# A graph network on one core: edge terms eight groups ahead, kept in a ring in SBUF

### What does this kernel compute?

```python
h = relu(layernorm(x)); h = h @ enc_w + enc_b; h_list = [h]
for l in range(3):
    e = edge_attr @ edge_w[l] + edge_b[l]                        # 16 -> 128 per edge
    msg = relu(h_list[l][src] + e)                               # gather of rows by src
    agg = segment_sum(msg, dst, num_segments=n_nodes)
    z = (1.0 + eps[l]) * h_list[l] + agg
    z = relu(z @ mlp_w1[l] + mlp_b1[l]) @ mlp_w2[l] + mlp_b2[l]
    h_list.append(relu(z))
out = x + concatenate(h_list, axis=1) @ out_w + out_b
```

### Which lines change?

Edge terms are made eight groups ahead in four banks, across the borders of loop bodies and layers. ScalarE copies each into one of eight slots of a new SBUF ring, `terms`. VectorE adds from there. One-hots are made four groups at a time; the window sums of four groups share a bank and one semaphore step, and their four windows are added in one go. GpSimd waits for the sums once in four groups. The output bias is added from SBUF and not from a PSUM copy. Node work moves to other places between the groups, and SyncE issues the stores of node rows and of the output there.

```diff
-NE_PS = 3
+NE_PS = 4
 NA_PS = 2
-NHOT = 4
+AHEAD = 8
+KEPT = 5
+NTERM = 8
+BATCH = 4
+NHOT = 2 * BATCH
...
+        terms = sb("terms", [P, NTERM, TG, D])
...
         @block.sync
...
+                        sp.wait_ge(rows_ready, i + (l * NU + 1 + N0))
+                        sp.dma_start(h_units[(l + 1) % 2][:, bass.ds(i, 1), :],
+                                     h_n[:, :, :].rearrange("p t d -> p (t d)").unsqueeze(1)).then_inc(stored, 16)
...
+                for half in range(2):
+                    if l < L - 1:
+                        sp.wait_ge(e_done, NFULL * RING + l * NG + half * HB + HB + S0)
+                        load_attr(0, half)
+                    store_unit(NFULL * 2 + half)
...
         @block.gpsimd
...
-                    if l or group >= RING:
-                        g.wait_ge(agg_done, l * NG + group + 1 + S0 - RING)
+                    if (l or group >= RING) and group % BATCH == 0:
+                        g.wait_ge(agg_done, l * NQ + (group - RING) // BATCH + 1 + S0)
...
         @block.scalar
...
+            def keep_terms(l, b, k):
+                tiles = real_tiles(b, k)
+                act.wait_ge(e_done, b * RING + (l * NG + k + 1 + S0))
+                nc.scalar.copy(terms[0:EP, k % NTERM, 0:tiles, :],
+                               e_ps[k % NE_PS][0:EP, 0:tiles * D].rearrange("p (t d) -> p t d", d=D))\
+                  .then_inc(placed, 1)
...
                         nc.scalar.activation(part, part, ACT.Relu).then_inc(relued, 1)
-                        if kk in (2, 3, 5)[:3 if l < L - 1 else 2] and groups - half * HB >= HB:
+                        if k + KEPT < RING:
+                            keep_terms(l, b, k + KEPT)
+                        elif not isinstance(b, int):
+                            keep_terms(l, b + 1, k + KEPT - RING)
+                        elif l < L - 1:
+                            keep_terms(l + 1, 0, k + KEPT - RING)
+                        if kk in (3, 5):
...
         @block.tensor
...
+                def sums(b, k):
+                    batch, i = k // BATCH, k % BATCH
+                    if i == 0:
+                        pe.wait_ge(hot_made, b * (RING // BATCH) + (l * NQ + batch + 1 + S0))
+                    pe.wait_ge(relued, b * RING + (l * NG + k + 1))
+                    last = window_sums(agg_ps[batch % NA_PS][:, i * WIN:(i + 1) * WIN], k, k % NHOT, real_tiles(b, k))
+                    if i == BATCH - 1:
+                        last.then_inc(agg_done, 1)
...
+                        if k < AHEAD:
+                            e_terms(l, b, k + AHEAD)
+                        elif not isinstance(b, int):
+                            e_terms(l, b + 1, k - AHEAD)
+                        elif l < L - 1:
+                            e_terms(l + 1, 0, k - AHEAD)
+                        sums(b, k)
+                        if kk in (2, 4, 6):
                             with pe.If(unit > 0):
...
         @block.vector
...
-                v.tensor_tensor(acc, outb_ps.rearrange("p (t d) -> p t d", d=D), acc, ALU.add)\
+                v.tensor_tensor(acc, outb[:, :].unsqueeze(1).broadcast_to([P, UT, D]), acc, ALU.add)\
...
-                        one_hot(k % NHOT, iota_ps, b * RING + k, tiles)
-                        if k >= 2:
-                            accumulate(k - 2)
-                        dve.wait_ge(e_done, first_group + (k + 1 + S0))
-                        dve.wait_ge(gathered[k], (b + (l * uses_of_slot(k) + 1)) * (16 * TG))
-                        add_terms(k, e_ps[k % NE_PS], tiles).then_inc(summed, 1)
...
+                def one_hots(b, batch):
+                    for k in range(batch * BATCH, (batch + 1) * BATCH):
+                        last = one_hot(k % NHOT, iota_ps[batch % NA_PS], b * RING + k, real_tiles(b, k))
+                    last.then_inc(hot_made, 1)
+
+                def add_group(b, k):
+                    tiles = real_tiles(b, k)
+                    dve.wait_ge(placed, b * RING + (l * NG + k + 1 + S0))
+                    dve.wait_ge(gathered[k], (b + (l * uses_of_slot(k) + 1)) * (16 * TG))
+                    part = rows[0:EP, k, 0:tiles, :]
+                    v.tensor_tensor(part, terms[0:EP, k % NTERM, 0:tiles, :], part, ALU.add).then_inc(summed, 1)
...
+                def accumulate(b, batch):
+                    at = [dve.snap(bases[k], min_val=0, max_val=NP)
+                          for k in range(batch * BATCH, (batch + 1) * BATCH)]
+                    dve.wait_ge(agg_done, b * (RING // BATCH) + (l * NQ + batch + 1 + S0))
+                    for base, k in zip(at, range(batch * BATCH, (batch + 1) * BATCH)):
+                        dve.wait_ge(added, b * RING + (l * NG + k + S0))
+                        i = k % BATCH
+                        add_window(base, agg_ps[batch % NA_PS][:, i * WIN:(i + 1) * WIN]).then_inc(added, 1)
...
+                for half in range(2):
+                    load_bases(NFULL, half)
+                    for batch in range(2 * half, 2 * half + 2):
+                        if batch < 3:
+                            add_groups(NFULL, batch + 1, 0, 3)
+                        if batch == 3:
+                            take_unit(NFULL * 2 + 1)
+                        accumulate(NFULL, batch)
...
```

More of the change, by code:

```diff
@@ L45, in gnn_kernel @@
     NBU = NG // HB
+    NQ = NG // BATCH
     L = w1.shape[0]
+    assert REST == RING and NG % (2 * BATCH) == 0 and RING == 2 * AHEAD and AHEAD == HB == 2 * BATCH
     HC = w1.shape[2] // D
@@ L305, in _, with load_attr @@
                     sp.dma_start(outb[:, :], out_b.partition_broadcast(P)).then_inc(s_par, 16)
+            def load_attr(body, half):
+                sp.dma_start(attr[half][0:KA - 1, :], ea_t[:, bass.ds((body * 2 + half) * (HB * EP), HB * EP)])\
+                  .then_inc(attr_in[half], 16)
+            load_attr(0, 0)
             sp.dma_start(dst_n, dst_g.rearrange("c (g e) -> c g e", g=GR)).then_inc(s_dst, 16)
@@ L314, in far_pass, with store, store_unit @@
                         sp.dma_start(far_idx[0:EP, :], src_t[:, bass.ds(g * TG, TG)]).then_inc(f_idx, 16)
[L315 to L324, removed]
+                        sp.dma_start(far_attr[0:KA - 1, :], ea_t[:, bass.ds(g * EP, EP)]).then_inc(f_attr, 16)
+                def store(i):
+                    if l < L - 1:
+                        sp.wait_ge(rows_ready, i + (l * NU + 1 + N0))
+                        sp.dma_start(h_units[(l + 1) % 2][:, bass.ds(i, 1), :],
+                                     h_n[:, :, :].rearrange("p t d -> p (t d)").unsqueeze(1)).then_inc(stored, 16)
+                    else:
+                        sp.wait_ge(o_added, i + (l * NU + 1 + N0))
+                        sp.dma_start(out[:, bass.ds(i * (UT * D), UT * D)].rearrange("p (t d) -> p t d", d=D),
+                                     out_acc[:, bass.ds(i * UT, UT), :]).then_inc(s_out, 16)
+                def store_unit(hb):
+                    unit = load_unit(sp, hb)
+                    with sp.If(unit > 0):
+                        store(unit_before(unit))
+                with nc.Fori(1, NFULL + 1, engines=(mybir.EngineType.SP,), hint_back_edge=True) as c:
                     for half in range(2):
@@ L327, in _ @@
                         load_attr(c, half)
[L328 to L335, removed]
+                        store_unit(c * 2 + (half - 2))
+                for half in range(2):
+                    if l < L - 1:
+                        sp.wait_ge(e_done, NFULL * RING + l * NG + half * HB + HB + S0)
+                        load_attr(0, half)
+                    store_unit(NFULL * 2 + half)
+                first = load_left(sp)
+                far_passes(sp, n_far, far_pass)
+                nodes_left(sp, first, store)
+                if l < L - 1:
+                    sp.wait_ge(rows_ready, ND + l * NU + (1 + N0))
+                    sp.dma_start(h_last[(l + 1) % 2], h_n[:, 0:LAST, :].rearrange("p t d -> p (t d)"))\
+                      .then_inc(stored, 16)
             sp.wait_ge(o_added, L * NU + N0)
@@ L383, in far_pass @@
                         for j in range(TG):
-                            gather(l, rows[0:EP, 0, j, :], far_idx[0:EP, j:j + 1]).then_inc(f_rows, 16)
+                            gather(l, rows[0:EP, RING - 1, j, :], far_idx[0:EP, j:j + 1]).then_inc(f_rows, 16)
                         g.wait_ge(f_rows, 16 * TG)
@@ L489, in far_pass @@
                     take(act, f_sum, 1)
-                    nc.scalar.activation(rows[0:EP, 0, :, :], rows[0:EP, 0, :, :], ACT.Relu).then_inc(f_msg, 1)
+                    nc.scalar.activation(rows[0:EP, RING - 1, :, :], rows[0:EP, RING - 1, :, :], ACT.Relu)\
+                      .then_inc(f_msg, 1)
             n_far = load_extra(act)
@@ L531, in node_body, with edge_body @@
                     relu_h(i)
[L532 to L536, removed]
+                def edge_body(b):
+                    for k in range(RING):
```

(87 more changed lines are left out.)

93 lines of the change are left out of this document (33 added, 60 removed).

### What did one profiled run look like?

How to read it: one execution, slowest core, us unless ns; L and a number is a source line. 1 busy time by engine, 2 the same in 40 slices (tenths; PEclk the granted TensorE clock), 3 DMA queues, 4 the chain that set the end, 5 groups by cost and what they waited for, 6 DMA issues and landing times.

```text
span 6321.4 us, 56283 instructions
## 1 busy us (share of the span) xinstructions
PE 4826.4 (76%) x14396; PEld 2999.9 (47%) x14397; DVE 1637.9 (26%) x4168; ACT 996.7 (16%) x1597; POOL 4741.0 (75%) x5075
## 2 busy tenths in 40 slices
PE   7977777777777777777777777777777777777777
PEld 5644444444444444444444444444444444444444
DVE  6322222222222222222222222222222222222222
ACT  5111111111111111111111111111111111111111
POOL 7777777777777677777777777767777777777776
PEclk8555555555555555555555555555555555555555
DMA  4222222222222222222222222222222222222223
GB/s 142 64 62 63 61 63 63 62 63 62 63 63 62 57 61 63 62 63 62 63 63 62 61 63 62 63 60 59 59 59 59 59 59 59 59 59 59 59 59 93
DMA packets 191126, 404.82 MB, mean 64 GB/s; under 512 B 85159, under 2 KB 87927, under 8 KB 190439
## 3 DMA queue, kind: packets, MB, share of 16 engines
q0 software_dynamic: 159456, 326.88, 20.7%
q1 hardware_dynamic: 21759, 56.75, 3.0%
q10 hardware_dynamic: 9840, 20.48, 0.9%
HBM read 378.08 MB, written 25.69 MB: 64 GB/s over the span
## 4 chain that ended last, share of the span: by engine, by line
POOL 34%; PE 24%; DMA 18%; issue 14%; DVE 6%; ACT 5%; DVEq 0%; SPq 0%; POOLq 0%; ACTq 0%
POOL rows L372 34%; DMA rows<-h_table,idx 18%; PE bank L624 17%; PE bank L620 5%; DVE rows L879 5%; ACT rows L543 4%; PE bank L643 1%; PE bank L645 0%; PE bank L598 0%; DVE onehot L741 0%; PE bank L590 0%; DVEq L945 0%; PE bank L651 0%; DMA rows<-dst_g 0%; PE bank L583 0%
## 5 line engine op out<-in xcount | busy, mean ns | idle before, releaser
L372 POOL DMA_INDIRECT rows<-h_table,idx x4983 | 4704.1, 944 | 1553.0 <-issue 1246.2
L624 PEld LDWEIGHTS bank<-onehot,rows 128*128 128x128 f32 x9966 | 2087.2, 306 | 2878.8 <-ACT rows L543 2754.1
L624 PE MATMUL bank<-onehot,rows 128*128 128x64 f32 x9966 | 2235.4, 400 | 1443.6 <-ACT rows L543 1442.6
L620 PE MATMUL bank<-edgew,attr 65*128 65x512 f32 x2496 | 2230.5, 1006 | 8.7 <-DMA w2s<-w 8.7
L879 DVE TENSOR_TENSOR rows<-bank,rows 128x512 f32<-128x512 f32 x1248 | 861.1, 690 | 4134.4 <-DMA rows<-h_table,idx 4084.5
L543 ACT ACTIVATE rows<-rows 128x512 f32<-128x512 f32 x1248 | 784.3, 629 | 5242.8 <-DVE rows L879 5242.8
L620 PEld LDWEIGHTS bank<-edgew,attr 65*128 65x128 f32 x2496 | 662.8, 309 | 268.6 <-issue 268.6
L865 DVE TENSOR_TENSOR onehot<-bank,dst_rel 128x256 f32<-128x256 f32 x1248 | 518.5, 415 | 211.6 <-issue 211.6
L875 DVE TENSOR_TENSOR agg_t<-bank,agg_t 128x64 f32 x1248 | 269.9, 216 | 276.6 <-PE bank L624 274.6
L664 PE MATMUL bank<-outw,h_t 128*128 128x128 f32 x588 | 150.1, 399 | 0.7 <-ACT h_t L515 0.7
L643 PE MATMUL bank<-agg_t,w1s 128*128 (+1 forms) x150 | 149.1, 1098 | 1.5 <-DVE agg_t L875 1.5
(11 more groups left out here) (83 smaller groups left out, 462.9 us busy)
## 6 DMA issues: line engine op xcount, KB each, us to landing
rows<-h_table,idx POOLq DMA_INDIRECT x4983, 2.5
attr<-ea_t SPq DMA_DIRECT2D x156, 256.0 KB, 3.7
h_table<-h_n ACTq DMA_DIRECT2D x48, 256.0 KB
h_table<-rows SPq DMA_DIRECT2D x24, 256.0 KB, 2.1
out<-out_acc SPq DMA_DIRECT2D x24, 256.0 KB, 3.3
out_acc<-x_t ACTq DMA_DIRECT2D x4, 1280.0 KB, 11.6
rows<-dst_g SPq DMA_DIRECT2D x1, 832.0 KB
rows<-dst_t SPq DMA_DIRECT2D x1, 832.0 KB, 9.2
```

The costliest lines, as they stand in the source:

```text
L372: return g.indirect_dma_start(dst, None, h_table[l % 2], bass.IndirectOffsetOnAxis(ap=index, axis=0))
L620: return nc.tensor.matmul(dst[0:EP, 0:tiles * D], cols, edgew[:, l, 0:tiles * D], start=True, stop=True)
L624: last = nc.tensor.matmul(dst[:, 0:WIN], rows[0:EP, slot, j, :], onehot[0:EP, hot_slot, j, :], start=(j == 0), stop=(j == tiles - 1))
```

### How fast was the old version?

| | before |
|---|---|
| time, median of 3 | 6321.97 us |
| profiled execution: its time, its span | 6323.32 us, 6321.4 us |
| busy PE / PEld / DVE / ACT / POOL | 76% / 47% / 26% / 16% / 75% |
| granted TensorE clock, mean | 0.574 |
| first gather starts, last gather starts | 58.2 us, 6307.3 us |
| idle of POOL before gathers, ended by the node rows' stores | 28.3 us, 2 times |
| gather, from issue to landing, median | 2.5 us |
| chain that ended last | POOL 34%, PE 24%, DMA 18%, issue 14%, DVE 6%, ACT 5% |

### What was expected?

GpSimd's queue of gathers was taken to bound the kernel. To 6322 us came 370 us for gathers blocked by adds and 10 us at layer ends, a little given back by earlier attribute loads: 6700 us, range 6332 to 7120.

### Did it help?

The kernel now needs 0.58% more time.

The changed kernel takes 6359.35 us, the median of 8 runs (6356.93 to 6361.09), against 6322.17 us before (8 runs in the same sessions, 6321.78 to 6322.93): 1.0058 times as long, 95% interval 1.0047 to 1.0069. It is slower by 37 us. The profiled execution took 6358.82 us, with a span of 6357.0 us against 6321.4 us, 35.6 us more.

A forecast was written before the change was run, and what follows sets the result against it.

The forecast's parts named there:

- the mechanism that it priced: Each group's VectorE add, now with two SBUF inputs, delays a gather by about 0.65 us; 370 us likeliest over 1248 groups.
- its term for the ends of layers: Serial window adds, a node unit's output ahead of the last sum and a late store: estimated 10 us over three layers.
- the start, which it put at nothing: Start of layer one: no cost was named there; earlier edge terms and ScalarE copies were held to lie off the path.
- GpSimd's gathers bound the kernel: Whole kernel: GpSimd's queue sets the time with 4983 gathers of 944 ns, one every 1.25 us.
- An add with both inputs in SBUF can hold up a gather: Each group's add: GpSimd and VectorE's second SBUF input seem to share one way in, so the add can delay a gather.
- the price of a collision: Per blocked gather: it ends at 1.62 instead of 0.94 us, about 0.65 us late.
- Right at that point: Steady state: the add begins 0.06 us after a gather's start, elsewhere 0.05 to 0.22; the gather needs the way at 0.11.
- half of 1248 groups blocked: All groups' adds: all blocked costs 810 us, half about 400 us; somewhat under half, 370 us, was taken as likeliest.
- the term sized at 370 us: Adds from SBUF that block gathers in somewhat under half of the 1248 groups: 370 us as the likeliest cost.
- Earlier edge terms, batched sums and fewer waits of GpSimd are off the path: Groups: TensorE, ScalarE and VectorE have idle time in each 5 us, so earlier terms, batched one-hots and fewer waits don't matter.
- An estimated 10 us at the ends of layers: Layer ends: four serial window adds, a node unit's output ahead of the last sum and a late store, over three layers.

### Why the direction was right and the size ten times too large

The change costs 37 us (6359.35 against 6322.17 us, ratio 1.0058, interval 1.0047 to 1.0069); 378 us were forecast (6700 us). The main cause of what was measured is the start of layer one. The first gather that reuses a ring slot, number 64, came 17.4 us later, 158.01 instead of 140.63 us, and gather 100, where the start's effects end, 18.7 us later, of 35.6 us between the two traced spans. Three things of the change meet there: edge terms and copies inside the loop that makes the output projection ahead of layer one, whose last add came 13.5 us later; bias adds from SBUF that stretched gathers by 7.9 us; and a release of ring slots only after the sums of four groups, for which the gathers, late as they were, waited another 3.6 us, and 17.8 us once the first two were taken out.

That the kernel became slower at all is in good part luck of the forecast: the mechanism that it priced, adds of edge terms that hold up gathers, gives 10 us, its term for the ends of layers some 8 us, and the start, which it put at nothing, 18.7 us.

**GpSimd's gathers bound the kernel: right.** There are 4983 of them in both kernels, one every 1.25 us, and all of the 35.6 us between the two traces is either a gather that took longer, a gather that started later, or the tail behind the last. Gathers busy for longer give 16.1 us, the two new waits at the start 12.4 us beyond the usual gap, longer waits for the node rows' stores 4.8 us, and the tail 3.3 us; the first gather starts 1.1 us earlier.

**An add with both inputs in SBUF can hold up a gather: right, and the price of a collision was near.** A gather that starts during one, 0.05 to 0.5 us after its start, ends 0.8 us after the add; the forecast had the gather end at 1.62 us, the longest that such an add made in the changed kernel was 1.47 us. The Trainium skill, on its page SBUF — State Buffer, section Who interferes with whom, states that a VectorE instruction with two SBUF inputs contends with a GpSimd instruction that reads SBUF, and that issue order decides who blocks. By that rule, the traces agree for the gathers: 1.35 us for a gather that began 0.15 us after such an add, 0.94 us for those that began ahead of one. They do not agree for the adds, which by the same rule would be the ones blocked when the gather began first: they took 0.69 us, as the add with one input in PSUM did, and the measurement decides. With a 0.95 us delay that moved nearly every add ahead of a gather, the changed kernel took 6792.95 us, and the kernel before with the same delay and its add from PSUM 6327.80 us.

**"Right at that point", half of 1248 groups blocked: wrong, and this is the step that failed.** The forecast took 0.94 minus 0.83 us for the time at which a gather first needs its way into SBUF, 0.11 us after its start, and set that beside adds that begin 0.05 to 0.22 us after one. For the end of an add the subtraction holds: an add that began earlier and ends up to 0.12 us after the gather's start does no harm. For the beginning of an add it does not hold. The traces show that a gather is safe from its own start on: adds in the same hundredth of a microsecond did nothing, and one 0.05 us ahead of it cost the full 0.5 us. In the steady state nine adds in ten begin between 0.00 and 0.25 us behind a gather, so the term sized at 370 us measured 10 us after the first 150 us. This lies close to the edge, and by chance: a gather lands 2.5 us after its issue, twice the 1.25 us between two gathers, so the add that waits for it begins just after a later gather has. In the kernel before, with ScalarE's copies made one group ahead and the add taken from them, one add in sixteen was late; the 72 gathers stretched by such adds took 27.9 us more, of 33 us that this kernel lost.

**Earlier edge terms, batched sums and fewer waits of GpSimd are off the path: wrong at the start.** In the steady state it holds. But the ring of 16 groups is filled once, before any sum is made, and then GpSimd waits for its first release. The change put eight edge terms ahead of the first sums and made the release cover four groups. Taking out the copies and edge terms from the output loop removed a 9.5 us wait at gather 32, and the kernel was no faster (6361.81 us): gather 100 was still 14.9 us late. Taking the bias add out of SBUF too removed the stretched gathers there, and the kernel was again no faster (6363.19 us), since GpSimd then stood for 17.8 us at group 16. With a release after each group as well, and node work moved, that wait was 7.1 us, gather 100 only 6.6 us late, and the kernel took 6343.83 us, against 6324.04 us before the change on that chip. What is left of the start, some 6 us, is not settled. Eight edge terms still come first, 7.1 us in that kernel, and behind them TensorE stood idle for 2.9 us, most likely for MLP weights whose load now stands on ScalarE's queue behind the first copies. A kernel with fewer edge terms ahead, or with the load first, was not tried.

**An estimated 10 us at the ends of layers: about right in size, the reason only in part.** The two borders and the tail measured 0.2, 4.7 and 3.3 us, 8.2 us in all. In layer two the last group's add comes 7.1 us after the last gather's start, behind windows and one-hots, instead of 3.4 us. The forecast named this order of work, but most of the 3.7 us is something else, a stretch in which VectorE is idle between its window adds and the profile shows no releaser:

```profile
4252.46 0.59 DVE L918 TENSOR_TENSOR agg_t<-bank,agg_t 128x64 f32 x2 [2.77 <-issue]
```

At the end of layer one, with the same order and no such stretch, the last add came 4.5 us after the last gather's start, and 5.5 us before the change. Why VectorE stood is open. Moving node work and windows forward won back 2.8 us of the tail, but not the second border.

### What carries over to other kernels?

Two operations that collide only in one order have a phase, and a forecast has to place it with pairs from the trace on both sides of the edge, not with a difference of two durations. Work that is off the path in the steady state can still be on it once, when a ring is first full: look for the first release and count all that now stands ahead of it. When a wait at the start is removed and the time stays, look for the next wait that takes the gain back before removing more.

### What did the runs show of the hardware?

- A gather's hold on the shared way into SBUF is not symmetric with the add's. An add with two SBUF inputs that begins inside a gather took 0.69 us, as with one input in PSUM (over all adds 693 against 690 ns on average), so the gather does not hold it for its 0.94 us. A gather that starts inside the add, up to 0.5 us after its start, ends 0.8 us after the add's end.
- In the kernel before with the delay, 231 gathers began inside a reduction of 768 elements with one SBUF input, 0.95 us long, and none took over 0.95 us. A scaling of 512 elements by a column of scalars, with one SBUF input and its output in SBUF, did stretch gathers, to 1.13 us where it began 0.16 us ahead: 44 of them in that kernel, none in the kernel before without the delay. So the number of SBUF inputs is not the whole rule.
- Repeated adds can lock into step with gathers: during the output loop of the changed kernel a bias add from SBUF began 0.06 us ahead of each of thirteen gathers in a row, each then 1.44 to 1.45 us long. A stretched gather and its gap take 1.75 us, and so does one step of the loop, also before the change.
